# The second statistics of a post stage, and the power behind them, moved seven slots later in the engines' orders

**Profile.** How to read it: one execution, slowest core, us unless ns; L and a number is a source line. 1 busy time by engine, 2 the same in 40 slices (tenths; PEclk the granted TensorE clock), 3 DMA queues, 4 the chain that set the end, 5 groups by cost and what they waited for, 6 DMA issues and landing times. The chain is left out here.

```text
span 2481.9 us, 22825 instructions
## 1 busy us (share of the span) xinstructions
PE 1721.2 (69%) x5716; PEld 673.0 (27%) x5716; DVE 1921.6 (77%) x2445; ACT 1297.0 (52%) x2050; POOL 1878.4 (76%) x634
## 2 busy tenths in 40 slices
PE   5777868586868767686868686868696874451770
PEld 2222323232222223232323231323232220110670
DVE  2058989888889798898989898988888889865202
ACT  2246565656555656565656566565656555431111
POOL 0059897978888878797988888897979788960556
PEclk9888989798898979898989898989898885665895
DMA  2084525244444334243434342525344343302852
GB/s 97 18 240 87 126 55 127 59 106 91 102 95 102 86 90 102 72 106 74 112 85 111 85 112 65 124 54 124 70 105 91 93 95 94 85 9 78 297 155 70
DMA packets 135466, 245.16 MB, mean 99 GB/s; under 512 B 25536, under 2 KB 77514, under 8 KB 135232
## 3 DMA queue, kind: packets, MB, share of 16 engines
q1 hardware_dynamic: 129472, 233.83, 37.9%
q0 software_dynamic: 5888, 10.29, 1.8%
HBM read 78.92 MB, written 31.13 MB: 44 GB/s over the span
## 5 line engine op out<-in xcount | busy, mean ns | idle before, releaser
L797 DVE TENSOR_TENSOR_SCAN h<-pa,carry,bq 128x512 f32<-128x512 f32 x1024 | 1261.7, 1266 | 118.8 <-ACT pa L660 117.6
L925 POOL TENSOR_TENSOR h<-h,c_rep 128x2048 f32<-128x2048 f32 x256 | 1157.4, 4530 | 192.0 <-DVE carry L802 191.9
L660 ACT ACTIVATE pa<-rep,neg_a 128x512 f32<-128x512 f32 x1024 | 694.9, 687 | 578.2 <-DVE h L797 576.9
L393 PE MATMUL pp<-xnt,w_c 128*128 128x512 f32 x1024 | 529.1, 660 | 73.5 <-ACT xs L572 48.2
L918 POOL TENSOR_TENSOR bq<-rep,b_rep 128x2048 f32<-128x2048 f32 x96 | 433.8, 4519 | 82.8 <-DVE h L797 80.3
L371 PE MATMUL py<-h,blk 128*32 128x512 f32 x2048 | 319.6, 697 | 251.2 <-DVE gate L808 217.7
L783 DVE TENSOR_TENSOR bq<-rep,pb 128x2048 f32<-128x2048 f32 x160 | 361.9, 2262 | 26.4 <-PE pb L428 26.4
L419 PE MATMUL pp<-xs,w_dtx 128*128 128x512 f32 x512 | 273.8, 669 | 74.8 <-DVE du L726 63.3
L393 PEld LDWEIGHTS pp<-xnt,w_c 128*128 128x128 f32 x1024 | 198.1, 205 | 370.9 <-issue 252.7
L400 PE MATMUL pp<-xnt,w_res 128*128 128x512 f32 x256 | 146.6, 700 | 75.2 <-DVE du L726 44.1
L371 PEld LDWEIGHTS py<-h,blk 128*32 128x32 f32 x2048 | 43.8, 116 | 463.3 <-issue 214.2
(11 more groups left out here) (157 smaller groups left out, 1591.7 us busy)
## 6 DMA issues: line engine op xcount, KB each, us to landing
rep<-du SPq DMA_DIRECT2D x1024, 128.0 KB, 2.4
c_rep<-bc_scratch SPq DMA_DIRECT2D x64, 256.0 KB, 4.8
combine_scratch<-zeros SPq DMA_DIRECT2D x16, 520.0 KB, 7.7
xt<-in_L_attn_x_dram SPq DMA_DIRECT2D x16, 512.0 KB, 3.6
b_rep<-bc_scratch SPq DMA_DIRECT2D x64, 128.0 KB, 3.5
xo<-in_L_attn_x_dram SPq DMA_DIRECT2D x16, 512.0 KB, 3.6
out_dram<-z SPq DMA_DIRECT2D x16, 512.0 KB, 3.0
hidden_scratch<-late SPq DMA_DIRECT2D x16, 512.0 KB, 3.3
```

The source lines that it names most:

```text
L393: mm = pe.matmul(pp[:], w_c[:, k, tap, m * P:(m + 1) * P], xnt[:, k, tap:tap + T], start=(n == 0 and tap == 0), stop=(n == 3 and tap == 3))
L660: act.activation(pa[:, decay_bank(t), :], rep[:, c % 2, t % 4, 0, :], ACT.Exp, scale=neg_a[:, a_column(t):a_column(t) + 1]).then_inc(s_exp, 1)
L797: v.tensor_tensor_scan(h[:, quad % 4, t % 4, :], pa[:, decay_bank(t), :], bq[:, quad % 2, t % 4, :], carry[:, par, t:t + 1], ALU.mult, ALU ...
L925: pool.tensor_tensor(h[:, quad % 4], h[:, quad % 4], c_rep[:, par, quad % 4, :].unsqueeze(1).broadcast_to((P, 4, T)), ALU.mult).then_inc(s ...
```

**Timings so far.**

- median of 3 runs: 2478.15 us (2477.71 to 2479.02)
- the profiled execution: time, span: 2483.63 us, 2481.9 us
- busy VectorE (DVE), GpSimd (POOL): 1921.6 us (77%), 1878.4 us (76%)
- busy TensorE (PE), ScalarE (ACT): 1721.2 us (69%), 1297.0 us (52%)
- scans on VectorE, L797: x1024, mean 1266 ns
- `states` on GpSimd, L925: x256, mean 4530 ns
- `inputs` on GpSimd, L918: x96, mean 4519 ns
- idle of VectorE before the statistics, L740: 104.0 us in all, ended by GpSimd's `z` at L908

**Task.**

```python
x1 = x + layernorm(mamba(layernorm(x)))        # scan over 4096 tokens: h = exp(A*dt)*h + dt*B*xs ; y = sum_n h*C
out = x1 + layernorm(experts(layernorm(x1)))   # layernorm(x1) is "hid", stored for the experts
```

**Change tried.** In the table `POST` the second entry of `stats` goes from 35 to 42 and the second entry of `pow` from 38 to 45. `stats` also sets where ScalarE makes `mean2` and `var2` (two slots behind it, so from 37 to 44). Nothing else moves: `x1` stays at slot 32, its store at 35, `hid` at 57.

```diff
 POST = dict(
-    load=-13, pe_out=(10, 11, 12, 13, 16, 17, 19, 20), dve_z=(15, 22), stats=(24, 35), pow=(27, 38), z2=30, x1=32,
+    load=-13, pe_out=(10, 11, 12, 13, 16, 17, 19, 20), dve_z=(15, 22), stats=(24, 42), pow=(27, 45), z2=30, x1=32,
     store_x1=35, hid=57, store_hid=59, pe_ht=(60, 63), act_ht=(62, 65), pe_w1=(66, 67), raw=70, silu=84, pe_w2=87,
     act_lg=89, store_lg=90)
```

**Estimate beforehand.** The prediction took VectorE's in-order scans and GpSimd's feeding of the odd inputs as the shared limit in the scan stage. Fifteen tiles at 3.3 us give 50 us, so 2428 us, range 2398 to 2458.

**After the run.** Change in run time: -2.5%.

| | before | after |
|---|---|---|
| median | 2478.59 us (2477.71 to 2479.69, 4 runs) | 2418.63 us (2415.26 to 2419.84, 4 runs) |
| the profiled execution: time, span | 2483.63 us, 2481.9 us | 2415.26 us, 2413.6 us |
| busy VectorE, GpSimd | 1921.6, 1878.4 us | 1923.0, 1877.0 us |
| idle of VectorE in front of the scans, ended by ScalarE's decay | 117.6 us | 142.7 us |
| idle of ScalarE in front of its decays, ended by VectorE | 576.9 us | 450.1 us |

The ratio is 0.9751, 95% interval 0.9739 to 0.9763: 60 us faster. The two profiled executions lie 68 us apart, because the one before, 2483.63 us, is slower than the four runs of the table and the one after is the fastest of its kernel; the medians give the gain.

A forecast was written before the change was run, and what follows sets the result against it.

The forecast's parts named there:

- That the wait was on the path: At slot 35 VectorE idles about 6.4 us for x1 while next scans could run; the change takes this wait away.
- That only part comes back, by GpSimd's order: GpSimd's order starts no earlier, so at slot 44 a tile gains at most 3.7 us of 6.4, say 3.3.
- That taking the power from in front of the inputs gives time: Without the second power (1.01 us and a follow-up) ahead, GpSimd's inputs of quad 11 end at 1011.6, not 1014.0.
- The size, 15 x 3.3 = 50 us: Gain at slot 44 after hand-offs, 3.3 us a tile over fifteen tiles; the last post stage has no scans to fill its wait.
- The gain should last into the next tile: Behind slot 48 GpSimd has idle time again, so slot 44's gain of 3.3 us a tile should carry on.
- The way to the other side: Wait moves to quad 11's inputs and ScalarE's decays around slot 42; power costs 1.2 us: about 19 us more, 2497; slower 0.06.

**Why the prediction was right.**

The main cause is shown: VectorE stood idle about 6.4 us in each tile, 104.0 us over the run, until GpSimd had made x1 (the sum that the next norm's statistics read), with scans behind it in its order that could have run. (A tile is 64 slots, one scan each; four slots make a quad.) With the statistics later in the order only the last tile's 6.3 us are left, and the kernel takes 2418.63 us where it took 2478.59. With the statistics left at slot 35 and only the power behind them (GpSimd's `var ** -0.5` of the same norm) moved from 38 to 45, it took 2480.04 us against 2480.71: nothing.

**That the wait was on the path** (VectorE stands in front of the statistics while the next scans could run). Right. The Trainium skill, page "PSUM — Partial Sum Buffer", section "Engine vs sequencer instructions", says that ScalarE, VectorE and GpSimd take their queues strictly first in, first out. The trace agrees: 6.36 us idle in front of one group of statistics, although the decays and inputs of the next scans were there.

**That only part comes back, by GpSimd's order** (x1, the mean of a later tile's norm, on which ScalarE's decays hang, and the inputs of quad 11, on which slot 44 hangs, come no earlier). Right, almost row by row. Told from x1's start at 998.36 as in the tile that was read, the forecast had that mean ready at 1002.6, the decay of slot 41 at 1005.4, the inputs of quad 11 at 1011.6 and slot 44 with them. Measured, moved by the 27.83 us between the two tiles' starts of x1: 1002.6, 1005.3, 1011.5 and 1012.2. So in the changed kernel the decay of slot 41 holds slot 44, and the inputs were ready 0.6 us before it. With x1 put at slot 34, behind the power of that later norm, VectorE waited 1.68 us at slot 44 for these inputs, so they are the next bound; that kernel took 2395.21 us.

**That taking the power from in front of the inputs gives time.** Only together with the other move. The prediction took the inputs' earlier end (1014.0 to 1011.6) as part of one sum. Moved alone, the power left them where they were, 11.1 us behind x1's start, and gained nothing. With the statistics at 39, moving the power from 39, in front of the inputs, to 42, behind them, was worth 21 us (2440.01 to 2418.82).

**The size, 15 x 3.3 = 50 us.** This is the step that was off: 60 us, or 4.0 us a tile. At slot 44 the gain was 3.2 us, as taken. The sum stopped there, and left out the wait of 1.22 us for ScalarE's decay at slot 45, which vanished as well, so that slot 45 gained 4.4 us. It also put at nothing what changes further behind. "The gain should last into the next tile" missed: in seven tiles of the middle, VectorE's wait at slot 49 for TensorE's spread of B over the partitions, which the scan inputs read, fell by 0.6 us, and a new wait of 1.47 us for the decay of slot 28 came in, which leaves 3.2 + 1.2 + 0.6 - 1.5 = 3.5 us a tile, as measured. In the first five tiles the kernel before had a wait at slot 28 already, and the gain was 5.0 us a tile. That the total of 60 us lies as near to 50 rests in part on left-out waits of both signs, which is luck.

The new wait at slot 28 goes with TensorE. The four matmuls that ScalarE's work in front of this decay waits for took 1.98 to 1.99 us in the seven middle tiles of the kernel before, where VectorE didn't wait, and 2.99 to 3.06 us in the same tiles of the changed kernel, where it waited 1.47 us each time. In three tiles of each the granted clock during them was 1.00 (the upper level, 2.4 GHz) and 0.63 to 0.64 (a mean over both levels). No run tries the clock alone.

**The way to the other side** (the wait only moves, and the power adds 1.2 us a tile, because it now stands right in front of the u product at slot 47, GpSimd's product of `dt` and `xs`). The wait did move in part, 2.77 us of it to slot 41, but not all. The u product did start 1.2 us later behind slot 44, 9.6 us (993.92 - 984.33) against 8.4 us (1023.73 - 1015.35), but it costs nothing that shows: no wait in VectorE's lists ends with it. With the statistics and the power at 39 and 42 or at 42 and 45 the kernels took 2418.82 and 2418.63 us; the power stands ahead of the u product in both.

**What to carry to other kernels.**

In an engine that takes its instructions in order, a consumer that waits for another engine should stand behind work that is ready. It need only pass the moment at which its input is made, and here four slots did as well as seven (2418.82 and 2418.63 us). Before summing, follow each engine's order from the wait to the first point where the engines meet again; that gives what comes back first (3.2 us of 6.36 here). Then look at the waits behind that point, which may vanish too (1.22 us at the next slot) or come in (1.47 us most of a tile later). An instruction in front of a critical one costs nothing while its engine would wait there anyway, and costs time once the other engine has caught up: here 0 us, and 21 us, which is 1.4 us a tile for a power and its follow-up of 1.2 us and a wait of 0.8. So judge two moves together.

**What the runs showed of the hardware.**

The same four matmuls of TensorE took three sizes of time, and the granted clock went with them: 1.99 us at 1.00 (the upper of the two levels, 2.4 GHz), 2.99 us at a mean of 0.64, 3.78 us at 0.50 (the lower level, 1.2 GHz). The rows stand in this order; the first and the third are from the kernel before, the second from the changed kernel. TensorE had stood idle for 2.21 us in front of the fast ones and for 3.90 us in front of the others. That holds for the first thirteen tiles of both kernels; with x1 at slot 34 some of these matmuls took 2.4 us behind 2.21 us of idle time, so the idle time just before doesn't settle it alone. Why the seven middle tiles are fast in one kernel and not in the other stays open.

```profile
1103.11 1.99 PE L419 MATMUL pp<-xs,w_dtx 128*128 128x512 f32 x4 [2.21 <-DVE du L726]
```

```profile
1070.38 2.99 PE L419 MATMUL pp<-xs,w_dtx 128*128 128x512 f32 x4 [3.90 <-DVE du L726]
```

```profile
576.41 3.78 PE L419 MATMUL pp<-xs,w_dtx 128*128 128x512 f32 x4 [3.90 <-DVE du L726]
```

The spans of GpSimd's products in the trace overlap a little: in the changed kernel the inputs of quad 11 start at 979.20 with a duration of 4.56 us, and the next product starts at 983.70, 4.50 us later.

```profile
983.70 9.02 POOL L925 TENSOR_TENSOR h<-h,c_rep 128x2048 f32<-128x2048 f32 x2
```

The Trainium skill, page "Perfetto Trace Analysis", section "GPSIMD Engine Instruction", advises timing GpSimd instructions by the spacing of consecutive starts and not by the reported duration. The difference is small here, 0.06 us of 4.5.
